# Two exponential graph stages: a second context bank, masks stored by one stage and loaded by the next, and a bias added after the product

**Profiler page.** One profiled execution on the slowest core, in us unless ns is written; L12 is line 12 of the kernel. 1 busy time (PEld: TensorE's weight loads), 2 busy tenths in 40 slices (PEclk: granted clock), 3 DMA queues, 4 the chain that ended last, 5 costly groups with the idle time before them and its releaser, 6 DMA issues. The chain is left out here.

```text
span 3172.5 us, 77899 instructions
## 1 busy us (share of the span) xinstructions
PE 2930.0 (92%) x21504; PEld 2833.5 (89%) x21504; DVE 2421.8 (76%) x7049; ACT 1677.8 (53%) x4632; POOL 2299.8 (72%) x3234
## 2 busy tenths in 40 slices
PE   8999995999999987999995999997899998999998
PEld 8999985999999977989985888886899998999998
DVE  7999994777777764666664777776688887799998
ACT  4555555788778862333332444444444444455554
POOL 5777784888888884677674888887466667577777
PEclk9999997999999998999998999998999999999999
DMA  5333322222222214333323444442322221333332
GB/s 157 94 93 95 91 74 67 68 66 65 59 66 66 64 40 89 72 72 70 72 61 76 97 96 96 96 96 62 86 65 65 64 67 50 87 93 92 93 94 73
DMA packets 745377, 249.60 MB, mean 79 GB/s; under 512 B 603458, under 2 KB 742722, under 8 KB 745154
## 3 DMA queue, kind: packets, MB, share of 16 engines
q1 hardware_dynamic: 745284, 248.48, 32.3%
HBM read 172.79 MB, written 75.50 MB: 78 GB/s over the span
## 5 line engine op out<-in xcount | busy, mean ns | idle before, releaser
L242 PE MATMUL bank<-w_lo,xTh 128*128 128x384 f32 x2304 | 776.5, 337 | 0.0
L243 PE MATMUL bank<-w_hi,xTl 128*128 128x384 f32 x2304 | 775.8, 337 | 0.0
L241 PE MATMUL bank<-w_hi,xTh 128*128 128x384 f32 x2304 | 774.4, 336 | 0.0
L241 PE MATMUL bank<-xTh,w_hi 128*128 128x256 f32 x1728 | 503.2, 291 | 87.7 <-POOL xTl L751 85.6
L242 PE MATMUL bank<-xTl,w_hi 128*128 128x256 f32 x1728 | 491.3, 284 | 0.0
L243 PE MATMUL bank<-xTh,w_lo 128*128 128x256 f32 x1728 | 491.0, 284 | 0.0
L241 PEld LDWEIGHTS bank<-w_hi,xTh 128*128 128x128 f32 x2304 | 435.2, 189 | 0.0
L243 PEld LDWEIGHTS bank<-w_hi,xTl 128*128 128x128 f32 x2304 | 434.4, 189 | 0.0
L242 PEld LDWEIGHTS bank<-w_lo,xTh 128*128 128x128 f32 x2304 | 434.1, 188 | 0.0
L241 PEld LDWEIGHTS bank<-xTh,w_hi 128*128 128x128 f32 x1728 | 333.3, 193 | 101.6 <-issue 87.3
L407 ACT ACTIVATE t<-z,sm 128x384 f32<-128x384 f32 x192 | 136.3, 710 | 428.9 <-DVE sm L528 428.9
(11 more groups left out here) (161 smaller groups left out, 8135.6 us busy)
## 6 DMA issues: line engine op xcount, KB each, us to landing
x<-scratch SPq DMA_DIRECT2D x1024, 48.0 KB, 2.3
scratch<-o SPq DMA_DIRECT2D x192, 192.0 KB, 2.0
res<-scratch SPq DMA_DIRECT2D x192, 192.0 KB, 2.4
adj<-adj SPq DMA_DIRECT2D x384, 64.0 KB, 2.0
scratch<-y SPq DMA_DIRECT2D x128, 192.0 KB, 1.9
x<-x SPq DMA_DIRECT2D x256, 48.0 KB, 2.3
res<-x SPq DMA_DIRECT2D x64, 192.0 KB, 2.4
x<-scratch SPq DMA_DIRECT2D x64, 192.0 KB, 3.1
```

The lines of the kernel that those rows point to most:

```text
L241: pe.matmul(out, lhs[0], rhs[0], start=first, stop=False)
L242: pe.matmul(out, lhs[0], rhs[1], start=False, stop=False)
L243: return pe.matmul(out, lhs[1], rhs[0], start=False, stop=last)
```

**Starting point.**

| what | value |
|---|---|
| time, median of 3 runs | 3174.68 us (3174.07 to 3177.38) |
| the profiled execution: its own time | 3174.18 us |
| its span in the profile | 3172.5 us |
| PE (TensorE matmuls) busy | 2930.0 us, 92% |
| DVE (VectorE) busy | 2421.8 us, 76% |
| ACT (ScalarE) busy | 1677.8 us, 53% |
| POOL (GpSimd) busy | 2299.8 us, 72% |
| DMA queues' packets | 249.60 MB, 32.3% of 16 engines' span |
| first TensorE bias matmul of the first exponential stage | at 1213.9 us |
| last TensorE bias matmul of the second | starts by 2199.4 us |

**Task.**

```
temper = sqrt(384)
adj_tri = triu(adj, k=1);  diag_mask = triu(adj, k=0) - adj_tri
h = x
for l in range(2):
    m_left, m_right = h @ W_left[l].T, h @ W_right[l].T
    u_left, u_right = h @ m_left.T / temper, h @ m_right.T / temper
    u = u_left * adj_tri + u_left * diag_mask + u_right * adj_tri.T
    delta = exp(u) * adj
    attention = delta / (sum(delta, axis=2) + 1e-10)
    h_lin = h @ W_lin[l].T + b_lin[l]
    ctx = attention @ h_lin
    h = relu((ctx - mean) / (std + 1e-3) * ln_a[l] + ln_b[l])
x = layernorm(x + h)
```

**Patch.** In both stages the context gets two banks and `h` one; xT is transposed and split one graph further ahead. In the first stage the linear layer's bias leaves TensorE: VectorE adds `row` times the row sum to the context. That stage stores the two masks and the transposed adjacency of each graph, 192 KB, in a scratch tensor that a later stage overwrites; the second stage loads them in place of the adjacency.

```diff
-    bG, bH, bU, bC = core.banks[0:3], core.banks[3:5], core.banks[5:7], core.banks[7]
+    bG, bU, bH, bC = core.banks[0:3], core.banks[3:5], core.banks[5], core.banks[6:8]
...
+                    if closing and is_live(K, c + 3):
+                        sp.wait_ge(S("ea"), T("ea", K, c + 3 - U))
+                        sl = (c + 3) % U
+                        sp.dma_start(masks[:, sl].rearrange("p a b -> p (a b)"), tile_of(kept, K, c + 3))\
+                            .then_inc(S(f"masks_loaded{sl}"), 16)
-                    if is_live(K, c + 3):
+                    if not closing and is_live(K, c + 3):
                         sp.wait_ge(S("mask_r"), T("mask_r", K, c + 3 - U))
...
+                    if is_live(K, c - 4):
+                        sp.wait_ge(S(event), T(event, K, c - 4))
+                        sp.dma_start(tile_of(dst, K, c - 4), result[:, c % 2]).then_inc(S(f"stored{c % 2}"), 16)
+                    if not closing and is_live(K, c - 1):
+                        sp.wait_ge(S("mask_l"), T("mask_l", K, c - 1))
+                        sl = (c - 1) % 2
+                        sp.dma_start(tile_of(kept, K, c - 1), masks[:, sl].rearrange("p a b -> p (a b)"))\
+                            .then_inc(S(f"masks_kept{sl}"), 16)
...
-                        pe.wait_ge(S("t"), T("t", K, c - 3))
+                        pe.wait_ge(S("t"), T("t", K, c - 4))
...
-                        pe.wait_ge(S("h_lo"), T("h_lo", K, c - 2))
-                        pe.matmul(bH[c % 2][:, 0:D], core.ones[:, :], core.bias[:, bias], start=True, stop=False)
+                        pe.wait_ge(S("h_lo"), T("h_lo", K, c - 1))
+                        if closing:
+                            pe.matmul(bH[:, 0:D], core.ones[:, :], core.bias[:, bias], start=True, stop=False)
...
-                    if is_live(K, c + 2):
-                        act.wait_ge(S("xT32"), T("xT32", K, c + 2))
+                    if is_live(K, c + 3):
+                        act.wait_ge(S("xT32"), T("xT32", K, c + 3))
                         act.wait_ge(S("u_ps"), T("u_ps", K, c - 1))
-                        act.activation(xT_of(c + 2)[0], xT32[:, c % 2], ACT.Copy).then_inc(S("xT_hi"), 1)
+                        act.activation(xT_of(c + 3)[0], xT32[:, (c + 3) % 2], ACT.Copy).then_inc(S("xT_hi"), 1)
...
-                    if is_live(K, c):
+                    if not closing and is_live(K, c):
                         pool.wait_ge(S(f"adjacency{c % U}"), B("adjacency", K, c, U, 16))
                         pool.wait_ge(S("w"), T("w", K, c - 2))
-                        pool.tensor_tensor(mask[:, c % 2, 1], adj[:, c % U], core.upper[:, :], ALU.mult).then_inc(S("mask_r"), 1)
+                        pool.wait_ge(S(f"masks_kept{c % 2}"), B("masks_kept", K, c - 2, 2, 16))
+                        pool.tensor_tensor(mask(c, 1), adj[:, c % U], core.upper[:, :], ALU.mult).then_inc(S("mask_r"), 1)
...
-                    if is_live(K, c + 2):
-                        pool.wait_ge(S("xT_hi"), T("xT_hi", K, c + 2))
+                    if is_live(K, c + 3):
+                        pool.wait_ge(S("xT_hi"), T("xT_hi", K, c + 3))
...
-                        dve.bn_stats(col(c, ST, 6), bC[:, 0:D]).then_inc(S("bn"), 1)
+                        if closing:
+                            dve.bn_stats(col(c, ST, 6), bC[c % 2][:, 0:D]).then_inc(S("bn"), 1)
+                        else:
+                            dve.wait_ge(S("t"), T("t", K, c - 4))
+                            dve.scalar_tensor_tensor(z[:, c % 2], row[:, :], bC[c % 2][:, D:D + 1], bC[c % 2][:, 0:D],
+                                                     op0=ALU.mult, op1=ALU.add).then_inc(S("z"), 1)
+                            dve.wait_ge(S("z"), T("z", K, c - 2))
+                            dve.bn_stats(col(c, ST, 6), z[:, c % 2]).then_inc(S("bn"), 1)
...
-                    if is_live(K, c + 1):
+                    if not closing and is_live(K, c + 1):
                         dve.wait_ge(S(f"adjblocks{(c + 1) % U}"), B("adjblocks", K, c + 1, U, 64))
...
-                    if is_live(K, c + 3):
-                        dve.wait_ge(S(f"blocks{(c + 3) % U}"), B("blocks", K, c + 3, U, 64))
-                        dve.wait_ge(S("xT_lo"), T("xT_lo", K, c + 1))
+                    if is_live(K, c + 4):
+                        dve.wait_ge(S(f"blocks{c % U}"), B("blocks", K, c + 4, U, 64))
+                        dve.wait_ge(S("xT_lo"), T("xT_lo", K, c + 2))
```

More of the change, by code:

```diff
@@ L66, in program @@
         attention(core, 1, scratch[0], scratch[1])
-        exp_gnn(core, 2, scratch[1], None, scratch[2], gain=2, bias=5)
-        exp_gnn(core, 3, scratch[2], scratch[1], scratch[3], gain=4, bias=6)
+        exp_gnn(core, 2, scratch[1], None, scratch[2], scratch[4], gain=2, bias=5)
+        exp_gnn(core, 3, scratch[2], scratch[1], scratch[3], scratch[4], gain=4, bias=6)
         digcn(core, 4, scratch[3], None, scratch[4], bias=7, gain=6, closing=False)
@@ L554, in _, with exp_gnn @@
                 steps(dve, body, 3, head=2)
-def exp_gnn(core, n, x_src, res_src, dst, gain, bias):
+def exp_gnn(core, n, x_src, res_src, dst, kept, gain, bias):
     nc = core.nc
@@ L574, in exp_gnn @@
         res = sb("res", [128, U, D]) if closing else None
-        adj = sb("adj", [128, U, N])
+        adj = None if closing else sb("adj", [128, U, N])
         xT = [sb(f"xT{i}", [128, 2, KT, 2, N], fp32r) for i in "hl"]
@@ L579, in exp_gnn @@
         h = [sb(f"h{i}", [128, 2, D + 2], fp32r) for i in "hl"]
-        adjB = sb("adjB", [128, U, N])
-        adjT = sb("adjT", [128, 2, N])
-        mask = sb("mask", [128, 2, 2, N])
+        adjB = None if closing else sb("adjB", [128, U, N])
+        M = U if closing else 2
+        masks = sb("masks", [128, M, 3, N])
         w = sb("w", [128, 2, N])
@@ L587, in exp_gnn @@
         eTs = [sb(f"eT{i}", [128, 2, N], fp32r) for i in "hl"]
+        z = None if closing else sb("z", [128, 2, D])
+        row = None if closing else sb("row", [128, D])
         t = sb("t", [128, 2, D])
@@ L600, in xT_of, with mask @@
             return [v[:, c // 2 % 2, :, c % 2] for v in xT]
+        def mask(c, i):
+            return masks[:, c % M, i]
         def tiles(bank):
@@ L613, in _ @@
                     core.load_weights(sp, n + 1)
+                if not closing:
+                    sp.dma_start(row[:, :], core.bias_in[bias:bias + 1].to_broadcast([128, D])).then_inc(core.sem("row"), 16)
                 result, event = (o, "o") if closing else (y, "y")
                 def body(K, c):
-                    if is_live(K, c - 4):
-                        sp.wait_ge(S(event), T(event, K, c - 4))
-                        sp.dma_start(tile_of(dst, K, c - 4), result[:, c % 2]).then_inc(S(f"stored{c % 2}"), 16)
                     if is_live(K, c + 4):
@@ L636, in _ @@
                     sp.wait_ge(S(f"stored{i}"), T(f"stored{i}", LAST, U - 1) * 8)
+                    if not closing:
+                        sp.wait_ge(S(f"masks_kept{i}"), G // 2 * 16)
             @block.tensor
@@ L664, in body @@
                         pe.wait_ge(S("h_lo"), T("h_lo", K, c - 2))
-                        pe.wait_ge(S("t"), T("t", K, c - 3))
+                        pe.wait_ge(S("t"), T("t", K, c - 4))
                         (eh, el), (hh, hl) = ([v[:, c % 2] for v in pair] for pair in (eTs, h))
-                        pe.matmul(bC[:, 0:D + 2], eh, hh, start=True, stop=False)
-                        pe.matmul(bC[:, 0:D], eh, hl[:, 0:D], start=False, stop=False)
-                        pe.matmul(bC[:, 0:D + 2], el, hh, start=False, stop=True).then_inc(S("ctx"), 1)
+                        pe.matmul(bC[c % 2][:, 0:D + 2], eh, hh, start=True, stop=False)
+                        pe.matmul(bC[c % 2][:, 0:D], eh, hl[:, 0:D], start=False, stop=False)
+                        pe.matmul(bC[c % 2][:, 0:D + 2], el, hh, start=False, stop=True).then_inc(S("ctx"), 1)
                     if c % 2 == 0 and is_live(K, c):
@@ L674, in body @@
                         xh, xl = xT_of(c)
-                        pe.wait_ge(S("h_lo"), T("h_lo", K, c - 2))
-                        pe.matmul(bH[c % 2][:, 0:D], core.ones[:, :], core.bias[:, bias], start=True, stop=False)
+                        pe.wait_ge(S("h_lo"), T("h_lo", K, c - 1))
+                        if closing:
+                            pe.matmul(bH[:, 0:D], core.ones[:, :], core.bias[:, bias], start=True, stop=False)
                         for kt in range(KT):
-                            last = mm3(pe, bH[c % 2][:, 0:D], [xh[:, kt], xl[:, kt]], [wh[:, 2, kt], wl[:, 2, kt]],
-                                       False, kt == KT - 1)
+                            last = mm3(pe, bH[:, 0:D], [xh[:, kt], xl[:, kt]], [wh[:, 2, kt], wl[:, 2, kt]],
+                                       not closing and kt == 0, kt == KT - 1)
                         last.then_inc(S("h_ps"), 1)
@@ L701, in h_hi @@
                         act.wait_ge(S("h_ps"), T("h_ps", K, c))
```

(53 more changed lines are left out.)

**Effect.** Run time stayed within half a per cent, down by 0.21%.

| | before | after |
|---|---|---|
| time, median of 14 runs each | 3175.19 us (3172.08 to 3177.57) | 3168.53 us (3166.43 to 3170.40) |
| ratio, 95% interval | | 0.9979 (0.9971 to 0.9987) |
| profiled execution: own time, span | 3174.18, 3172.5 us | 3169.32, 3167.5 us |
| PE busy | 2930.0 us | 2904.3 us |
| DVE busy | 2421.8 us | 2487.2 us |

What follows compares the result with a forecast made beforehand. It took TensorE as nearly the bound where the change acts: 3174.7 us, less 84 us gross gain, plus 12 us given back, made about 3103 us. The range was 3065 to 3145 us, held 8 times in 10.

Steps and rivals of the forecast that it cites:

- Where the change acts TensorE is nearly the bound.: Both exponential stages: TensorE runs back to back but for short waits, longest for xT's low half and the norm t.
- gross gain of 84 us: Forecast saving before costs: 53 us of waits, 11 us of bias matmuls, about 20 us for waits longer than modelled.
- The removed waits, 53 us, plus 20 us for modelled ends.: Both stages: earlier xT split and two context banks save 53 us; waits counted from modelled matmul ends add about 20.
- The bias matmul, 11 us.: First stage: it takes 0.17 us of TensorE per graph; without it 64 graphs save 11 us.
- GpSimd loses both mask products: Second stage: named beside the earlier xT split as relief for GpSimd, within the 53 us of removed waits.
- The new VectorE pass, about 0.55 us, 12 us given back.: VectorE's extra 128 x 384 pass per graph partly delays splits of g or h; 12 us returned, nearly all first stage.
- The sync queue can't step below 6.7 us.: First stage: 7.46 us between stores, about 1.2 idle; the mask store takes 0.4 to 0.65, leaving about 6.7 us minimum.
- The strongest way to the other side.: VectorE's order sets the step: pass costs 38 us, single h bank 45, ending near 3194 us; chance of slower 0.05.

**Why the prediction was wrong.**

**The main cause.** The change removed waits of TensorE, but in both exponential stages the step is then set by rings through VectorE, ScalarE and GpSimd, in which each waits for the one before it once per graph and TensorE has no part; and the change put time into those rings. In the second stage taking the mask products off GpSimd let its 1.0 us subtraction for the low half of xT start just ahead of y, the sum of the rectified norm and the residual that VectorE makes once for each graph; y rose from a mean of 0.715 us to 1.244 us, and with the subtraction left out the stage was 45.1 us shorter and the kernel took 3123.3 us instead of 3168.5. In the first stage VectorE's bias pass is worth 22.2 us, shown once the sync engine's full queue was relieved of the mask store. Without the pass and with that store issued by ScalarE the first stage took 434.3 us, 32 us less than before the change; the pass gives back 22 of these 32 us, and 10.5 us were gained.

- **"Where the change acts TensorE is nearly the bound."** This is the step that failed. TensorE was busy and its waits short, but its waits for xT's low half and for t, 53 us in the two stages, were signs of slow partners as well as costs. After the change they were gone and 91 us of waits for VectorE's low half of g, the split m products, stood there. Leaving out a third of the matmuls of the m products (for `m_left` and `m_right`), some 130 us of TensorE's work, made the kernel before faster by 57 us, less than the gross gain of 84 us that was forecast; so TensorE did count there, but other engines stood close behind it. The changed kernel got nothing from it (3171.4 us).
- **The removed waits, 53 us, plus 20 us for modelled ends.** The waits did go, but the sum took each for time of the whole stage. The first stage's steady part gained 10.5 us, the second's 1.4. No run shows the 20 us.
- **The bias matmul, 11 us.** It is gone from TensorE. What it alone brought was not run; where TensorE waits for VectorE, shorter work gives longer waits.
- **GpSimd loses both mask products: counted as a help in the second stage.** This was the dearest error. Two short operations of about 0.5 us stood between GpSimd's gain pass, which releases y, and its subtraction of 128x384, so that y met a short product or started just ahead of the subtraction; without them the subtraction started first in 51 of 64 graphs. The Trainium skill, "SBUF — State Buffer", section "Who interferes with whom", says that a VectorE instruction with two SBUF inputs contends with a GpSimd instruction that reads SBUF. The traces agree: y, which reads t and the residual, took 1.36 us beside that subtraction and 0.56 us where it was left out.
- **The new VectorE pass, about 0.55 us, 12 us given back.** Its size was right (0.61 us); its cost on the ring is 22.2 us. That VectorE "runs almost without pause" was misread: in the first stage of the kernel before it was busy 290 of 468 us and waited 171. In the graphs of odd number VectorE's wait for GpSimd's sigma (2.17 us in one such turn) leaves room for it, in the even ones nothing does.
- **The sync queue can't step below 6.7 us.** It stepped at 6.95 to 7.6 us, nearly the 7.2 us that the ring gives (14.4 us per pair of graphs). The queue was the second limit: with the bias pass alone left out the first stage gained just 5.8 us, and VectorE then waited 20.5 us for mask stores; with that store issued by ScalarE as well, the stage was another 15.8 us shorter. A late mask store also stopped VectorE for 6.04 us at the first stage's start.
- **The strongest way to the other side.** It named VectorE's order as what could set the step, and 38 us for the pass: the right mechanism, given too little weight in the sum. Its other half, a wait for the single bank of h, does not appear among TensorE's waits.

How the 32 us of the first stage divide between the earlier split of xT, the second context bank and the missing matmul was not separated.

**What to carry to other kernels.**

An engine that is 90% busy with short waits is the bound only if the others could run faster than it does: follow one value from a slow engine through the others back to itself, in the timeline, and compare that turn with the busy engine's sum of work, before counting a removed wait as time. When short operations are taken off GpSimd, look at what slides into their place, and whether it will start just ahead of a VectorE operation that reads two tensors in SBUF, as the subtraction did here with y (0.56 us without it, 1.36 us beside it). A quick test for the true bound is to take work off the suspected engine alone: if the time stays, the waits will only move.

**What the runs showed of the hardware.**

- GpSimd and VectorE held each other for much of an operation's length, and one that started clearly ahead held the other. y had a median of 0.558 us without GpSimd's subtraction. Where the subtraction started 0.06 to 0.17 us ahead, y took 1.34 us on average and the subtraction 1.00 to 1.11; in the turn shown y ended 0.41 us after the subtraction did, so it did not share with it but largely waited. Where the two started within 0.02 us of each other, 27 times before the change and 3 times after it, it was the subtraction that was held: y took 0.54 to 0.56 us and the subtraction 1.40 to 1.43.
- Less work for TensorE lowered its granted clock only where its waits were long ones: with a third of the matmuls of the m products left out, 0.93 in both stretches after the change (29 waits of 70.4 us together in the first stage), 1.00 and 0.99 before it (91 waits of 58.4 us for t and xT's low half in the first stage). Between its two levels of 1.2 and 2.4 GHz that is an average over the stretch. Whether the lower clock cost time was not separated: the changed kernel took 3171.4 us with fewer matmuls and 3168.5 with all of them.
